# State-space mix: two tiles of weights brought ahead, group outputs drained by ScalarE, the root on VectorE alone

**Profile.** One profiled execution on the slowest core, in us unless ns is written; L12 is line 12 of the kernel. 1 busy time (PEld: TensorE's weight loads), 2 busy tenths in 40 slices (PEclk: granted clock), 3 DMA queues, 4 the chain that ended last, 5 costly groups with the idle time before them and its releaser, 6 DMA issues. The chain is left out here.

```text
span 2306.2 us, 99850 instructions
## 1 busy us (share of the span) xinstructions
PE 1865.0 (81%) x37528; PEld 1286.8 (56%) x37528; DVE 1904.0 (83%) x3658; ACT 1616.7 (70%) x3249; POOL 1007.8 (44%) x995
## 2 busy tenths in 40 slices
PE   0296665888888566499999998677999999999967
PEld 0023335777777344389999997343554544454432
DVE  6798986999999599689989987783888888888865
ACT  0299985888888699689999998456555555555532
POOL 0000006999999200178888886001434444444311
PEclk9997668999999666699999999799999999999979
DMA  2103766666565167655555552212322322222210
GB/s 59 14 1 89 165 163 141 123 122 123 122 123 121 32 157 166 157 110 109 107 105 110 108 105 53 93 28 67 92 83 73 91 74 81 79 85 82 61 56 19
DMA packets 435513, 216.09 MB, mean 94 GB/s; under 512 B 301259, under 2 KB 404843, under 8 KB 435304
## 3 DMA queue, kind: packets, MB, share of 16 engines
q1 hardware_dynamic: 430120, 210.73, 39.2%
q10 hardware_dynamic: 5312, 4.31, 0.8%
HBM read 161.97 MB, written 52.96 MB: 93 GB/s over the span
## 5 line engine op out<-in xcount | busy, mean ns | idle before, releaser
L865 PE MATMUL pQ<-QM,QX 128*128 128x64 f16 (+1 forms) x5760 | 531.5, 216 | 2.1 <-issue 2.1
L863 PE MATMUL pQ<-neigh_lo,QX 128*128 128x32 f16 (+1 forms) x5760 | 519.8, 188 | 2.1 <-issue 2.1
L863 PEld LDWEIGHTS pQ<-neigh_lo,QX 128*128 128x128 f16 x5760 | 494.9, 103 | 5.4 <-issue 2.8
L865 PEld LDWEIGHTS pQ<-QM,QX 128*128 128x128 f16 x5760 | 486.9, 104 | 1.8 <-issue 1.7
L961 POOL TENSOR_TENSOR Dm<-Sc,mx 128x450 f32<-128x450 f32 x384 | 365.8, 953 | 77.8 <-DVE mx L921 77.8
L968 POOL TENSOR_TENSOR Ap<-E,R 128x450 f32<-128x450 f32 x384 | 366.0, 953 | 67.9 <-DVE R L934 57.5
L998 ACT ACTIVATE Vs<-pQ 128x480 f32<-128x480 f32 (+1 forms) x384 | 295.6, 770 | 4.7 <-PE pH L891 3.0
L930 DVE STREAM_TRANSPOSE AT<-Ap 128x480 f32<-128x480 f32 x384 | 259.3, 675 | 33.4 <-PE pH L891 10.9
L1963 POOL TENSOR_TENSOR MT<-cb,decay 128x512 f32 (+1 forms) x128 | 164.0, 1302 | 247.4 <-PEq L1731 150.6
L1011 ACT ACTIVATE E<-Dm 128x450 f32<-128x450 f32 x384 | 224.1, 584 | 60.1 <-POOL Dm L961 60.0
L921 DVE TENSOR_REDUCE mx<-Sc 128x15 f32<-128x450 f32 x384 | 224.0, 583 | 15.2 <-ACT Sc L992 15.1
(11 more groups left out here) (362 smaller groups left out, 3584.5 us busy)
## 6 DMA issues: line engine op xcount, KB each, us to landing
QM<-scratch_q SPq DMA_DIRECT2D x192, 240.0 KB, 2.7
QX<-scratch_q SPq DMA_DIRECT2D x768, 60.0 KB, 2.5
scratch_q<-QT SPq DMA_DIRECT2D x120, 360.0 KB, 4.8
Wg<-in_in_proj SPq DMA_DIRECT2D x64, 256.0 KB, 2.7
Wh<-in_in_proj SPq DMA_DIRECT2D x64, 256.0 KB, 2.8
Wo<-in_out_proj SPq DMA_DIRECT2D x64, 256.0 KB, 2.6
W_s<-in_in_proj SPq DMA_DIRECT2D x16, 256.0 KB, 2.7
CT<-scratch_c SPq DMA_DIRECT2D x192, 11.2 KB, 2.2
```

The costliest lines, as they stand in the source:

```text
L863: nc.tensor.matmul(pQ[:, p, u // PB, o + 32:o + BW], qx[u], W["neigh_lo"][:, 0:O], start=False, stop=True, skip_group_check=True)
L865: last = nc.tensor.matmul(pQ[:, p, u // PB, o:o + BW], qx[u], qm[u], start=False, stop=True, skip_group_check=True)
```

**Old kernel.**

- median time, and span of the profiled execution: 2311.38 us, 2306.2 us
- busy share of the span: PE 81%, DVE 83%, ACT 70%, POOL 44%
- the decay stage and what follows it: decay activations start at 1550.5 us, the first matmul of the mix at 1587.6 us
- the mix: VectorE reads the sum of squares of group 0 at 1688.5 us and of group 7 at 2221.2 us
- at each group's end: ScalarE has two table loads, 1.28 us each, beside its 0.21 us square root
- `Wo` split on VectorE: 1618 ns on average over 64, of the same shape as the `Wg` split with 760 ns

**Reference program.**

```python
proj = jnp.einsum('bsd,od->bso', h, in_proj_w)      # gate, hidden + B + C, dt
hBC = silu(causal_conv(hBC, conv_w, conv_b))
...                                                   # scan over the 32 tokens, decays from dt and A
yg = y * silu(gate)
ygr = yg.reshape(b, s, 8, 1024)
ygr = ygr * rsqrt(mean(ygr * ygr, axis=-1, keepdims=True) + 1e-5)
y = ygr.reshape(b, s, 8192) * gnorm_w
out = residual + einsum('bsd,od->bso', y, out_proj_w)
```

**Patch.** The weights of tiles 0 and 1 (gate and hidden) are loaded in the prepare block into the raw buffers that its own tiles leave free, and both float16 parts are made there by VectorE, into `W16`, which now lives in the outer scope. The mix loads `ident` and `chan` first and goes on with tile 2. At a group's end ScalarE copies the four banks of `pO` to `raw_o` in SBUF (`drained` releases the next group's output matmuls), and VectorE adds them to `acc` two at a time in the next two steps, behind the gating multiply. The inverse root is made by VectorE from an integer first guess and three Newton steps (14 small instructions in place of the reciprocal and four), placed behind the convolution at the end of the step. The square root on ScalarE is gone.

```diff
--- before.py
+++ after.py
@@ -1396,6 +1396,9 @@
             for t in range(4, NB):
                 sp.wait_ge(w_split, t - 3)
                 weights(t)
+            for j in range(4):
+                sp.wait_ge(w_split, NB - 3 + j)
+                sp.dma_start(W[:, j, :, :], io["in_proj"][j // 2 + CT_ * (j % 2)]).then_inc(t_in[j], 16)
 
         @block.scalar
         def _(act):
@@ -1545,6 +1548,12 @@
                     v.tensor_copy(parts[:, 2, :], rest[:, 1, :]).then_inc(parts_ready, 1)
                 if t >= 4 and t % 2 == 0:
                     mask(t // 2 - 2)
+            for j in range(4):
+                dve.wait_ge(t_in[j], 16 * (NB // 4 + 1))
+                ahead = P["W16"][:, j % 2, j // 2, :, :, :]
+                link(v.tensor_scalar(ahead[:, 0, :, :], W[:, j, :, :], 2.0 ** 10, None, ALU.mult))
+                link(v.scalar_tensor_tensor(ahead[:, 1, :, :], W[:, j, :, :], 2.0 ** 10, ahead[:, 0, :, :],
+                                            ALU.mult, ALU.subtract))
             mask(GR - 2)
             mask(GR - 1)
             v.tensor_tensor(x1[:, :, :], x1[:, :, :], xin[:, :, :], ALU.add)
@@ -1637,7 +1646,7 @@
         chan = sb("chan", [128, 2, CT_])
         Wg = sb("Wg", [128, 2, DT, 128])
         Wh = sb("Wh", [128, 2, DT, 128])
-        W16 = sb("W16", [128, 2, 4, 2, DT, 128], F16)
+        W16 = P["W16"]
         h16 = P["h16"]
         Wo = sb("Wo", [128, 2, D])
         taps = sb("taps_m", [128, CT_ * 5])
@@ -1653,6 +1662,7 @@
         yw = sb("yw", [128, 2, 2, TOK], F16)
         Wo16 = sb("Wo16", [128, 2, 2, D], F16)
         rms = sb("rms", [128, 4, TT])
+        raw_o = sb("raw_o", [128, TT, D])
         pG = ps("pG", [128, 512])
         pX = ps("pX", [128, 512])
         pT = ps("pT", [128, 512])
@@ -1687,8 +1697,7 @@
         out_mm = sem("out_mm")
         ssq_mm = sem("ssq_mm")
         ssq_read = sem("ssq_read")
-        rms_var = sem("rms_var")
-        rms_root = sem("rms_root")
+        drained = sem("drained")
         rms_link = sem("rms_link")
         rms_done = sem("rms_done")
         folded = sem("folded_m")
@@ -1708,20 +1717,23 @@
             def step(k, at):
                 if at(0):
                     t, r = at(0)
-                    if isinstance(t, int) and t == 1:
-                        sp.dma_start(chan[:, :, :], io["chan"]).then_inc(const_in, 16)
-                        sp.dma_start(ident[:, :], io["ident"]).then_inc(const_in, 16)
-                    sp.wait_ge(w_split, t * 2 + 2)
-                    sp.dma_start(Wg[:, k % 2, :, :], io["in_proj"][bass.ds(t, 1), :, :, :]
-                                 .rearrange("a p d o -> (a p) d o")).then_inc(g_in[k % 2], 16)
-                    sp.dma_start(Wh[:, k % 2, :, :], io["in_proj"][bass.ds(t + CT_, 1), :, :, :]
-                                 .rearrange("a p d o -> (a p) d o")).then_inc(h_in[k % 2], 16)
+                    if isinstance(t, int) and t < 2:
+                        sp.sem_inc(g_in[t], 16)
+                        sp.sem_inc(h_in[t], 16)
+                    else:
+                        sp.wait_ge(w_split, t * 2 + 2)
+                        sp.dma_start(Wg[:, k % 2, :, :], io["in_proj"][bass.ds(t, 1), :, :, :]
+                                     .rearrange("a p d o -> (a p) d o")).then_inc(g_in[k % 2], 16)
+                        sp.dma_start(Wh[:, k % 2, :, :], io["in_proj"][bass.ds(t + CT_, 1), :, :, :]
+                                     .rearrange("a p d o -> (a p) d o")).then_inc(h_in[k % 2], 16)
                 if at(4):
                     (t, _), k3 = at(4), (k - 4) % U
                     sp.wait_ge(wo_split, t + 1)
                     sp.dma_start(Wo[:, k3 % 2, :], io["out_proj"][bass.ds(t, 1), :, :]
                                  .rearrange("a p o -> (a p) o")).then_inc(o_in[k3 % 2], 16)
 
+            sp.dma_start(ident[:, :], io["ident"]).then_inc(const_in, 16)
+            sp.dma_start(chan[:, :, :], io["chan"]).then_inc(const_in, 16)
             steps(sp, step, T, U)
 
         @block.tensor
@@ -1750,7 +1762,7 @@
                     pe.wait_ge(wo_split, t + 3)
                     pe.wait_ge(yw_ready, t + 3)
                     if k4 == 0:
-                        pe.wait_ge(folded, r * 4 + 4)
+                        pe.wait_ge(drained, r * 4 + 4)
                     for q in range(TT):
                         for a, b in ((0, 0), (0, 1), (1, 0)):
                             last = nc.tensor.matmul(pO[:, q, :], yw[:, k4 % 2, a, q * 128:(q + 1) * 128],
@@ -1802,6 +1814,8 @@
             act.sem_inc(hid_silu, 2)
             act.sem_inc(sq_ready, 2)
             act.sem_inc(yw_high, 2)
+            act.sem_inc(w_high, 4)
+            act.sem_inc(drained, 4)
 
             def step(k, at):
                 if at(0):
@@ -1824,8 +1838,10 @@
                     nc.scalar.activation(sq[:, k3 % 2, :], yg[:, k3 % 2, :], ACT.Square).then_inc(sq_ready, 1)
                 if at(4) and (k - 4) % U == U - 1:
                     t, r = at(4)
-                    act.wait_ge(rms_var, r + 1)
-                    nc.scalar.activation(rms[:, 1, :], rms[:, 0, :], ACT.Sqrt).then_inc(rms_root, 1)
+                    act.wait_ge(out_mm, t + 3)
+                    act.wait_ge(folded, r * 4 + 4)
+                    for q in range(TT):
+                        nc.scalar.activation(raw_o[:, q, :], pO[:, q, :], ACT.Copy).then_inc(drained, 1)
                 if at(0):
                     t, r = at(0)
                     act.wait_ge(hid_mm, t + 5)
@@ -1839,7 +1855,7 @@
                                          ACT.Silu).then_inc(hid_silu, 1)
 
             def split_step(k, at):
-                if at(0):
+                if at(0) and not (isinstance(at(0)[0], int) and at(0)[0] < 2):
                     t, r = at(0)
 
                     for i, raw, raw_in, used_mm in ((0, Wg, g_in, gate_mm), (1, Wh, h_in, hid_mm)):
@@ -1863,7 +1879,7 @@
             dve.sem_inc(yg_ready, 4)
             dve.sem_inc(ssq_read, 1)
             dve.sem_inc(folded, 4)
-            dve.sem_inc(w_split, 4)
+            dve.sem_inc(w_split, 8)
             dve.sem_inc(wo_split, 2)
             dve.sem_inc(yw_ready, 2)
 
@@ -1885,24 +1901,14 @@
                     v.tensor_scalar(rms[:, 0, :], pT[:, 0:TT], 1.0 / (INNER // GR), EPS, ALU.mult, ALU.add)\
                         .then_inc(ssq_read, 1)
                     dve.wait_ge(ssq_read, r + 2)
-                    v.tensor_copy(rms[:, 3, :], rms[:, 0, :]).then_inc(rms_var, 1)
-                    dve.wait_ge(rms_root, r + 1)
-                    base = r * 4
-                    rr, tm = rms[:, 2, :], rms[:, 3, :]
-                    v.reciprocal(rr, rms[:, 1, :]).then_inc(rms_link, 1)
-                    dve.wait_ge(rms_link, base + 1)
-                    v.tensor_tensor(tm, rr, rr, ALU.mult).then_inc(rms_link, 1)
-                    dve.wait_ge(rms_link, base + 2)
-                    v.tensor_tensor(tm, tm, rms[:, 0, :], ALU.mult).then_inc(rms_link, 1)
-                    dve.wait_ge(rms_link, base + 3)
-                    v.tensor_scalar(tm, tm, -0.5, 1.5, ALU.mult, ALU.add).then_inc(rms_link, 1)
-                    dve.wait_ge(rms_link, base + 4)
-                    v.scalar_tensor_tensor(rr, rr, 2.0 ** -12, tm, ALU.mult, ALU.mult).then_inc(rms_done, 1)
-                    dve.wait_ge(rms_done, r + 1)
-                    dve.wait_ge(out_mm, t + 3)
-                    for q in range(TT):
-                        v.scalar_tensor_tensor(P["acc"][:, q, :], pO[:, q, :], rms[:, 2, q:q + 1], P["acc"][:, q, :],
-                                               ALU.mult, ALU.add).then_inc(folded, 1)
+                for lag in (5, 6):
+                    if at(lag) and (k - lag) % U == U - 1:
+                        _, r = at(lag)
+                        dve.wait_ge(rms_done, r + 1)
+                        for q in (2 * (lag - 5), 2 * (lag - 5) + 1):
+                            dve.wait_ge(drained, r * 4 + q + 5)
+                            v.scalar_tensor_tensor(P["acc"][:, q, :], raw_o[:, q, :], rms[:, 2, q:q + 1],
+                                                   P["acc"][:, q, :], ALU.mult, ALU.add).then_inc(folded, 1)
                 if at(1):
                     (t, r), k1 = at(1), (k - 1) % U
                     dve.wait_ge(hid_turned, t + 1)
@@ -1931,6 +1937,26 @@
                         v.scalar_tensor_tensor(late, raw[:, :, 0:S - d], taps[:, bass.ds(t * 5 + TAPS - 1 - d, 1)], late,
                                                ALU.mult, ALU.add).then_inc(conved, 1)
 
+                if at(4) and (k - 4) % U == U - 1:
+                    t, r = at(4)
+                    base = r * 13
+                    var, tm = rms[:, 0, :], rms[:, 3, :]
+                    guess = rms[:, 1, :].bitcast(I32)
+                    v.tensor_scalar(guess, var.bitcast(I32), 1, None, ALU.logical_shift_right).then_inc(rms_link, 1)
+                    dve.wait_ge(rms_link, base + 1)
```

(16 more changed lines are left out.)

**Outcome.** The kernel needs nearly the same time, 0.22% less.

The changed kernel takes 2306.77 us (median of 15 runs), the kernel before 2311.38 us (15 runs); the ratio is 0.9978, with an interval of [0.9968, 0.9988]. A second comparison gave 2306.36 us beside 2309.92 us, ratio 0.998 [0.9968, 0.9993]. So the change wins 3.6 to 4.6 us, about 0.2%, and less than half of the 10 us that were forecast.

The account below looks back on a forecast made before the run. TensorE was taken to bound the mix. Start 4.5 us plus group ends 6 us less 1.5 us at the end made 9 us, with about 1 us for the clock 10 us: 2301.4 us, range 2296.0 to 2307.0 us.

Parts of the forecast that it names:

- TensorE bounds the mix, and only its idle time can be won: In the mix, TensorE is busy for 416.28 of 425 us, VectorE for 357.11 us; only TensorE's idle time counts.
- The start brings about 4.5 us, and the moved work costs nothing: Mix start: tiles 0 and 1 split beforehand win 4.5 us; added load and split fall into 21.22 us of VectorE idling.
- About 1 us back from the clock at the start: First twelve matmuls of the mix, 4.61 us at half clock: a shorter idle gap gives back about 1 us.
- Each group end keeps 0.9 us of the 1.74 us that TensorE idles there, 6 us in all: Group ends: clearing the path to the Wo split keeps 0.9 us each, times seven, 6 us; part of the wait returns.
- 1.5 us lost at the very end: End of the mix: the longer root stands in the open, 1.4 us more without ScalarE's detour, about -1.5 us in all.
- The way to a slower kernel that I had named: Group ends: root and adds collide with GpSimd, delaying Wo split in two steps; net 2 us a group, 2315.4 us; slower 0.03.

**Why the prediction was right in direction and wrong in its second half.**

The main cause of the measured gain is the early start: in the changed kernel's profile it is worth 3.63 us of the mix, which became 3.18 us shorter in all. With the weights of tiles 0 and 1 loaded and split during the decay stage and nothing else changed, the kernel took 2307.28 us beside 2309.69 us, while the group-end part alone (ScalarE drains `pO`, later adds, root on VectorE) took 2315.31 us, which is slower. The forecast of 2301.4 us was 5.4 us too low: the measured 2306.77 us lies at the upper edge of the range of 2296.0 to 2307.0 us. That it lies inside is luck: 2.74 us of the gain come from a clock at the close of the mix that the forecast did not have, and without them the kernel would have taken about 2309.5 us.

- *TensorE bounds the mix, and only its idle time can be won.* Right, up to the last adds: an undisturbed step is 9.33 us at full clock in every kernel tried, and up to there every gain or loss was a wait of TensorE or a clock level.
- *The start brings about 4.5 us, and the moved work costs nothing.* Right in kind: counted from VectorE's first instruction of the mix, the first matmul started 4.19 us earlier. VectorE still idled for 21.24 us before the mix, and the decay stage took 33.90 us instead of 33.45 us from ScalarE's table load on, 33.42 us with the early weights alone.
- *About 1 us back from the clock at the start.* Wrong: the first twelve matmuls took 5.17 us (granted clock 0.52) after 4.21 us of idling, where before they took 4.61 us (0.59) after 8.37 us. Halving the gap did not keep the clock, and 0.56 us of the 4.19 us went there; with the early weights alone the pass took 4.33 us, and the start was worth 4.36 us.
- *Each group end keeps 0.9 us of the 1.74 us that TensorE idles there, 6 us in all.* This step failed. The 1.29 us wait at the group's end did go, and that step became 1.46 us shorter; but the three steps behind it became 1.71 us longer in all, where the forecast had counted 0.84 us. The group period rose from 77.80 to 78.06 us, a loss of 0.26 us, 1.85 us over seven. I took VectorE's average slack, 16% of a step, for slack that the added instructions could use. But what stands between a convolution and the next `Wo` split is bounded in one step. In an undisturbed step of the kernel before VectorE idles for 0.62 us ahead of the `Wo` split, and the split ends 2.98 us before its output matmul starts (1741.07 and 1744.05 us): 3.6 us of room. Into that went 2.7 us of root, 1.4 us of adds, and 0.7 us because the `yw` split now ran beside GpSimd's sum (1.43 us instead of 0.74 us): 4.8 us, 1.2 us too many, and TensorE's step became 1.09 us longer. And as VectorE was still behind one step later, with the second pair of adds to come, the next two steps were long too, 9.88 and 9.82 us instead of 9.33 us: there TensorE's transposes waited for `hid`, which ScalarE makes from the late convolution. One Newton step instead of three brought the period down to 76.53 us and the kernel to 2297.89 us, and the same adds moved behind the convolution to 76.91 us and 2302.2 us. So length and place of the added VectorE instructions are the cause. GpSimd alone does not make the wait: with the short root the `yw` and `Wo` splits still took 1.44 and 1.78 us, and TensorE waited for neither in that step; what its 0.7 us cost beside the full root was not measured by itself.
- *1.5 us lost at the very end.* Right: from reading the last sum of squares to the last add it takes 5.72 us instead of 4.38 us, 1.34 us more.
- *What the sum did not have.* At the close of the mix the kernel before ran two passes of output matmuls mostly at half clock (4.45 us each, 4.36 and 4.39 us in a second profile) and the changed kernel none (2.76 us in both of its profiles); that is 2.74 us in the first pair of profiles, and without it the mix would have gained 0.4 us: the early start less the two losses, 1.85 us at the group ends and 1.34 us at the very end. Why the clock holds there (granted clock 1.00 instead of 0.79 over the stretch) stays open: the same matmuls after the same 2.25 us wait took 2.76 us in the changed kernel and 4.14 to 4.45 us in the others.

The way to a slower kernel that I had named, adds and root pushing back the `Wo` split in two steps of each group, is what happened at the group ends, at a net 0.26 us a group. I had priced it at 2 us a group in words but at 7 us over seven groups, 1 us each, in the sum; both are too much.

The Trainium skill, in "VectorE: DVE Perf Modes", rules for kernel authors, says of chained operations to keep their number small, as each pays for emptying the pipeline. The trace agrees: on 128x4 elements each root instruction took 0.16 to 0.20 us and the next began about 0.20 us after it had, and eight fewer of them made the period 1.53 us shorter. In "SBUF — State Buffer", two separate sides, it says that a VectorE operation with two SBUF inputs and a GpSimd operation that reads SBUF exclude each other on a shared port pair for a whole instruction. The trace agrees in kind: the `Wo` split took 0.68 us with GpSimd idle and 1.75 us beside it.

**What to carry to other kernels.**

Average slack of an engine does not tell the slack of one stretch (here 1.5 us a step by the average, 3.6 us where the work went, and 4.8 us were put there): ask how long the instructions between two hand-overs may become before the bounding engine waits, and put work that nobody waits for (here the adds) behind the hand-over, which was worth 1.15 us a group with the same instructions. Count the instructions of a chain of tiny ones: here 14 of them, 2.7 us on 128x4 elements, replaced a square root of 0.21 us with two table loads on ScalarE and six small instructions on VectorE. And test the parts of a change one by one; a small gain here was a gain, a loss and a shift of the clock in one.

**What the runs showed of the hardware that was not expected.**

- TensorE's clock at one and the same place differed between nearly equal kernels. After 2.25 us of idling the first closing pass ran in 2.76 us (full level, 2.4 GHz) in two profiles of the changed kernel, and in 4.45, 4.36, 4.45, 4.14, 4.26 and 4.45 us (granted clock 0.62 over a pass of 4.45 us) in two of the kernel before and four of the variants. The Trainium skill ("TensorE: Matmul & The Clock Gate", what's actually happening) says that the activity monitor runs free and does not restart with the kernel, which would make the outcome a matter of timing; no run here tests that by itself.
- A shorter idle stretch did not spare the first pass the low clock: 4.18 to 4.21 us of idling was followed by 5.17, 5.05, 4.33, 4.34 and 4.44 us for twelve matmuls, 8.37 to 8.40 us of idling by 4.61, 4.51 and 4.56 us; at full clock they take 2.75 us.
